# A deeper gather ring, the last attention's weights in PSUM, and the router attention's scores one step ahead

**Profiler page.** The page is one execution under the profiler, slowest core; times in us unless marked ns, Lnnn a source line. Parts: engine busy times, 40 slices in busy tenths (PEclk is TensorE's granted clock), DMA queues, the critical chain, the costliest instruction groups (busy, mean ns, idle before and its releaser), DMA issues. The chain is left out here.

```text
span 5273.8 us, 71065 instructions
## 1 busy us (share of the span) xinstructions
PE 3329.6 (63%) x17311; PEld 2491.2 (47%) x17312; DVE 3021.7 (57%) x7505; ACT 1600.5 (30%) x2745; POOL 2053.0 (39%) x1895
## 2 busy tenths in 40 slices
PE   0440045698797694376761699868345567777677
PEld 0430045587686584254550244357234445555555
DVE  8886667687687555133435754442445555555563
ACT  0233034476575121133330454322101222222221
POOL 1136300200100352656551100025377877777662
PEclk9999999899898796587885899979677788888899
DMA  0311135452552322211123554422343333333241
GB/s 32 74 19 44 15 130 217 165 157 84 188 157 74 109 63 89 88 33 28 32 39 115 195 175 155 166 91 65 123 96 88 89 88 88 82 82 85 78 76 29
DMA packets 316878, 501.31 MB, mean 95 GB/s; under 512 B 143110, under 2 KB 231501, under 8 KB 314664
## 3 DMA queue, kind: packets, MB, share of 16 engines
q1 hardware_dynamic: 188710, 259.82, 15.8%
q0 software_dynamic: 83888, 189.73, 13.9%
q10 hardware_dynamic: 44114, 50.05, 2.8%
HBM read 367.16 MB, written 137.50 MB: 96 GB/s over the span
## 5 line engine op out<-in xcount | busy, mean ns | idle before, releaser
L2394 POOL DMA_INDIRECT l3a_got<-rows,l3a_idx x832 | 994.4, 1195 | 352.8 <-issue 255.2
L2470 PE MATMUL ps<-l3a_v,ident 128*128 x2032 | 602.5, 461 | 470.5 <-DVEq L2597 348.2
L2470 PEld LDWEIGHTS ps<-l3a_v,ident 128*128 128x128 f32 x2032 | 458.8, 231 | 611.4 <-issue 515.3
L1660 PE MATMUL ps<-l0a_all_rows,l0a_w 128*128 128x257 f32 x2500 | 561.2, 385 | 39.2 <-DVE l0a_w L1769 38.1
L1660 PEld LDWEIGHTS ps<-l0a_all_rows,l0a_w 128*128 128x128 f32 x2500 | 474.8, 192 | 126.3 <-issue 55.8
L2832 POOL DMA_INDIRECT l1a_got<-rows,l1a_idx x352 | 351.0, 997 | 254.2 <-DVEq L3034 133.5
L2070 PE MATMUL ps<-l2a_table,l2a_count 128*128 128x512 bf16 x1875 | 409.3, 381 | 38.7 <-ACT l2a_count L1995 38.7
L2420 ACT ACT_TABLE_LOAD x90 | 115.5, 1283 | 754.1 <-issue 388.1
L2855 PE MATMUL ps<-xt,l1w_w 128*128 x640 | 226.2, 502 | 170.2 <-issue 77.0
L2070 PEld LDWEIGHTS ps<-l2a_table,l2a_count 128*128 128x128 bf16 x1875 | 183.9, 98 | 264.4 <-issue 46.5
L2591 DVE TENSOR_TENSOR l3a_v<-l3a_got,l3a_p_kept x127 | 291.5, 2296 | 1.5 <-issue 1.2
(11 more groups left out here) (1015 smaller groups left out, 6453.6 us busy)
## 6 DMA issues: line engine op xcount, KB each, us to landing
l0a_held<-counts SPq DMA_DIRECT2D x130, 640.0 KB
counts<-count_held SPq DMA_DIRECT2D x13, 3200.0 KB
l2a_held<-counts SPq DMA_DIRECT2D x65, 640.0 KB
l3a_got<-rows,l3a_idx POOLq DMA_INDIRECT x832
l_y<-l1a_y_sb ACTq DMA_DIRECT2D x20, 640.0 KB
l2a_table<-rows SPq DMA_DIRECT2D x16, 640.0 KB, 5.2
l2a_state<-l1a_fresh ACTq DMA_DIRECT2D x1, 9984.0 KB
l2a_seen<-l2a_state POOLq DMA_DIRECT2D x12, 768.0 KB, 6.0
```

The lines of the kernel that those rows point to most:

```text
L1660: ins = pe.matmul(sums_of(n, k, D + 1), w[:, at, k * P:(k + 1) * P], all_rows[:, at, 1:RW], start=(at == 0), stop=(at == HI - 1))
L2394: pool.indirect_dma_start(out=got[:, at:at + RW], out_offset=None, in_=rows[:, :], in_offset=bass.IndirectOffsetOnAxis(ap=idx[:, a, k:k + ...
L2470: ins = pe.matmul(totals, c.ident[:, :], rows_now[:, k, :, :].rearrange("p h d -> p (h d)"), start=(k == 0), stop=(k == ADDED - 1))
```

**Old kernel.**

| What | Value |
|---|---|
| Median of 3 runs | 5281.09 us (5267.52 to 5287.58) |
| The profiled execution's own time | 5275.35 us |
| Its span | 5273.8 us |
| Busy in the span: TensorE, VectorE, ScalarE, GpSimd | 3329.6, 3021.7, 1600.5, 2053.0 us |
| Gathers of the last attention (832) | 994.4 us busy, mean 1195 ns; 352.8 us idle before them |
| Gathers of the router's attention (352) | 351.0 us busy, mean 997 ns; 254.2 us idle before them |
| Large multiply of the last attention (127) | 291.5 us busy, mean 2296 ns |

**Computes.**

```python
# router of the second feed-forward layer
e = leaky_relu(a_src[src] + a_dst[dst], 0.2)
ee = exp(e - segment_max(e, dst)[dst])
alpha = ee / (segment_sum(ee, dst)[dst] + 1e-16)
agg = segment_sum(h[src] * alpha[:, :, None], dst)       # [M, 4, 4]
# last graph layer
h = einsum('nf,fhd->nhd', x, W)                          # [3125, 8, 32]
e = leaky_relu(a_src[src] + a_dst[dst], 0.2)
e_exp = exp(e - segment_max(e, dst)[dst])
alpha = e_exp / (segment_sum(e_exp, dst)[dst] + 1e-16)
out = relu(segment_sum(h[src] * alpha[:, :, None], dst).reshape(N, -1) + bias)
# last feed-forward layer: the two best of 8 experts per token, gelu
```

**Change tried.** The ring of both attentions has six buffers in place of four. In the last attention the exponentials go to one PSUM bank, where a pair of buffers in SBUF took them by turns; so ScalarE waits until the multiply of the octet before has read the bank, the column with the factor for older sums is copied out, and the gather buffer is given back right behind the multiply. In the router's attention scores are formed one octet ahead of the values, with the exponentials in two SBUF buffers by turns, and the gather buffer is given back behind the multiply.

```diff
-RING = 4
+RING = 6
...
 # last attention
-        p_kept = sb("p_kept", [P, 2, SLOTS + 1, H])
+        older = sb("older", [P, H])
...
+        p = ps[:, 7, 0:(SLOTS + 1) * H].rearrange("p (s h) -> p s h", h=H)
...
-                def weights(o):
+                def weights():
                     act.wait_ge(shifted, 1)
                     act.sem_clear(shifted)
-                    act.activation(kept(o), d[:, :, :], ACT.Exp).then_inc(exped, 1)
+                    act.wait_ge(released, 1)
+                    act.sem_clear(released)
+                    act.activation(p, d[:, :, :], ACT.Exp).then_inc(exped, 1)
...
-                def values_of(o, opening, closing):
+                def values_of(o, opening, closing, shared=False):
                     rows_now = weighed_rows(o)
...
-                    weight = kept(o)
+                    weight = p[:, 0:SLOTS, :]
+                    if not opening:
+                        ch.add(dve.tensor_copy(older[:, :], p[:, SLOTS, :]))
                     ch.add(dve.tensor_copy(rows_now[:, :, :, DH], weight))
                     ch.add(dve.tensor_tensor(rows_now[:, :, :, 0:DH], buffer(o)[:, :, 0:D].rearrange("p s (h d) -> p s h d", h=H),
                                              weight.unsqueeze(3).broadcast_to([P, SLOTS, H, DH]), ALU.mult))
                     ch.join()
+                    dve.sem_inc(released, 1)
+                    if not shared:
+                        dve.sem_inc(freed, 1)
                     if not opening:
                         add_sums()
-                        ch(dve.tensor_tensor(acc[:, :, :], acc[:, :, :], spread(kept_last(o), DH + 1), ALU.mult))
+                        ch(dve.tensor_tensor(acc[:, :, :], acc[:, :, :], spread(older[:, :], DH + 1), ALU.mult))
                     dve.sem_inc(valued, 1)
...
 # router's attention
-                    def edges(o, row):
-                        ch.restart()
+                    def scores_of(o, row, opening):
...
+                        if not opening:
+                            dve.wait_ge(exped, 1)
+                            dve.sem_clear(exped)
                         ch(dve.tensor_tensor(d[:, :, :], e[:, :, :], top[:, :].unsqueeze(1).broadcast_to([P, SLOTS + 1, H]), ALU.subtract))
                         dve.sem_inc(shifted, 1)
                         ch(dve.tensor_copy(e[:, SLOTS, :], top[:, :]))
-                        dve.wait_ge(weighed, 1)
-                        dve.sem_clear(weighed)
+                    def values_of(o, closing):
+                        if closing:
+                            dve.wait_ge(exped, 1)
+                            dve.sem_clear(exped)
...
                         ch.join()
+                        if not closing:
+                            dve.sem_inc(freed, 1)
...
-                    edges(begins // SLOTS, begins % SLOTS)
+                    first, last = begins // SLOTS, ends // SLOTS
+                    scores_of(first, begins % SLOTS, True)
                     beside()
-                    with dve.Fori(begins // SLOTS + 1, ends // SLOTS + 1) as o:
-                        dve.sem_inc(freed, 1)
-                        edges(o, closing_row(ends, o))
+                    with dve.Fori(first + 1, last + 1) as o:
+                        ch.restart()
+                        scores_of(o, closing_row(ends, o), False)
+                        values_of(o - 1, False)
+                    ch.restart()
+                    values_of(last, True)
```

More of the change, by code:

```diff
@@ L2299, in attend_heads_beside_experts @@
         gathered = [sem(f"got_{a}") for a in range(RING)]
-        shifted, exped, freed, valued, summed = (sem(n) for n in ("shifted", "exped", "freed", "valued", "summed"))
+        shifted, exped, released, freed, valued, summed = (sem(n) for n in ("shifted", "exped", "released", "freed", "valued", "summed"))
         blank, blank_in = sem("blank"), sem("blank_in")
-        p_kept = sb("p_kept", [P, 2, SLOTS + 1, H])
+        older = sb("older", [P, H])
         varied, rooted, normed, flipped, turned = (sem(n) for n in ("varied", "rooted", "normed", "flipped", "turned"))
@@ L2412, in _ @@
                 act.wait_ge(weights_in, 16 * n_loads)
-                kept = lambda o: p_kept[:, bass.ds(o % 2, 1), :, :].rearrange("p o s h -> p (o s) h")
-                def weights(o):
+                def weights():
                     act.wait_ge(shifted, 1)
                     act.sem_clear(shifted)
-                    act.activation(kept(o), d[:, :, :], ACT.Exp).then_inc(exped, 1)
+                    act.wait_ge(released, 1)
+                    act.sem_clear(released)
+                    act.activation(p, d[:, :, :], ACT.Exp).then_inc(exped, 1)
                 def tile(t, begins, ends, at):
                     first, last = begins // SLOTS, ends // SLOTS
-                    weights(first)
-                    weights(first + 1)
+                    weights()
+                    weights()
                     at(0)
                     with act.Fori(first + 2, last + 1) as o:
-                        weights(o)
+                        weights()
                     at(1)
@@ L2562, in _ @@
                 spread = lambda ap, n: ap.unsqueeze(2).broadcast_to([P, H, n])
-                kept = lambda o: p_kept[:, bass.ds(o % 2, 1), 0:SLOTS, :].rearrange("p o s h -> p (o s) h")
-                kept_last = lambda o: p_kept[:, bass.ds(o % 2, 1), SLOTS, :].rearrange("p o h -> p (o h)")
                 def scores_of(t, o, row, opening):
@@ L2624, in tile @@
                     values_of(last - 1, False, None)
-                    dve.sem_inc(freed, 1)
                     ch.restart()
-                    values_of(last, False, 1)
+                    values_of(last, False, 1, shared=True)
                     ch.restart()
@@ L2767, in attend_beside_experts @@
         blank, blank_in = sem("blank"), sem("blank_in")
-        e, d, p = (sb(n, [P, SLOTS + 1, H]) for n in ("e", "d", "p"))
+        e, d = (sb(n, [P, SLOTS + 1, H]) for n in ("e", "d"))
+        p_kept = sb("p_kept", [P, 2, SLOTS + 1, H])
         v = sb("v", [P, SLOTS, VW])
@@ L2781, in attend_beside_experts @@
         warmed, warm = sb("warmed", [P, 1]), sem("warm")
-        shifted, weighed, closed, kept, placed = (sem(n) for n in ("shifted", "weighed", "closed", "kept", "placed"))
+        shifted, exped, closed, kept, placed = (sem(n) for n in ("shifted", "exped", "closed", "kept", "placed"))
         product, hidden, used, emptied, y_out = (sem(n) for n in ("product", "hidden", "used", "emptied", "y_out"))
@@ L2786, in attend_beside_experts, with weights @@
         y_rows = y.rearrange("e r d -> (e r) d")
+        def weights(o, lo, hi):
+            return p_kept[:, bass.ds(o % 2, 1), lo:hi, :].rearrange("p o s h -> p (o s) h")
         def buffer(o, lo, hi):
@@ L2890, in attend_tile, with exponentials @@
                 def attend_tile(t, at):
-                    def exponentials():
+                    def exponentials(o):
                         act.wait_ge(shifted, 1)
                         act.sem_clear(shifted)
-                        act.activation(p[:, :, :], d[:, :, :], ACT.Exp).then_inc(weighed, 1)
+                        act.activation(weights(o, 0, SLOTS + 1), d[:, :, :], ACT.Exp).then_inc(exped, 1)
                     begins, ends = stream.bounds(act, t)
-                    exponentials()
+                    exponentials(begins // SLOTS)
                     at(0)
                     with act.Fori(begins // SLOTS + 1, ends // SLOTS + 1) as o:
-                        exponentials()
+                        exponentials(o)
                     at(1)
@@ L3015, in edges @@
                         ch(dve.tensor_copy(e[:, SLOTS, :], top[:, :]))
-                        dve.wait_ge(weighed, 1)
-                        dve.sem_clear(weighed)
+                    def values_of(o, closing):
+                        if closing:
+                            dve.wait_ge(exped, 1)
+                            dve.sem_clear(exped)
+                        mine, older = weights(o, 0, SLOTS), weights(o, SLOTS, SLOTS + 1).rearrange("p s h -> p (s h)")
                         ch.add(dve.tensor_tensor(v[:, :, :].rearrange("p s (h d) -> p s h d", h=H),
                                                  buffer(o, 0, VW).rearrange("p s (h d) -> p s h d", h=H),
-                                                 p[:, 0:SLOTS, :].unsqueeze(3).broadcast_to([P, SLOTS, H, DH]), ALU.mult))
-                        ch.add(dve.tensor_tensor(by_head(acc), by_head(acc), spread(p[:, SLOTS, :]), ALU.mult))
+                                                 mine.unsqueeze(3).broadcast_to([P, SLOTS, H, DH]), ALU.mult))
+                        ch.add(dve.tensor_tensor(by_head(acc), by_head(acc), spread(older), ALU.mult))
                         ch.join()
-                        ch.add(dve.tensor_tensor(p[:, SLOTS, :], p[:, SLOTS, :], den, ALU.mult))
+                        if not closing:
```

(4 more changed lines are left out.)

**Outcome.** The edit cost 8.8% of the run time.

The changed kernel takes 5743.12 us (median of 8 runs, 5724.44 to 5748.84), the kernel before 5280.44 us beside it (8 runs): a ratio of 1.0876, 95% interval 1.086 to 1.0891. It is slower by 463 us. The profiled execution has a span of 5756.7 us, against 5273.8.

What follows compares the result with a forecast made beforehand. TensorE's experts were to set the router's pace, VectorE's and TensorE's serial chain the last attention's: 5281 - 55 (router's) - 73 (last) = 5153 us, 8 times in 10 between 5060 and 5235; faster by over 0.5% 0.87.

Steps and rivals of the forecast that it cites:

- The stall of gathers beside the multiply would go: Last attention: with weights in PSUM, most of GpSimd's gather stall beside the large multiply, 832 x 0.195 = 162 us, goes.
- So only waits for rows come back, about 100 us: Last attention: VectorE's and TensorE's serial chain nearly fills a late tile of about 50 us, so gain about 100 us.
- forecast to give 73 us: Last attention: about 100 us of waits for rows, less 15 us of copies and 12 us of tile-end waits.
- Two more buffers take up waits for buffers: Router's attention: two more take up pieces up to 11.2 us of 133.5 us; last attention: deeper ring removes most buffer waits.
- The router's attention would give 55 us, because scores go a step ahead: Router's attention: of 133.5 us waits for buffers and 56.4 us for exponentials, less than half is gained, 55 us.
- The strongest way to slower: exponentials exposed behind the single bank, 5422 us: Last attention: table load and exponential exposed at all 127 octets, waits for rows unchanged: 5281 + 196 - 55; slower 0.05.
- Small costs: Last attention: copy per octet about 15 us, tile-end bank waits about 12 us, four more octets at the end nothing.

Runs made afterwards that it cites:

- both pauses that were tried: Changed kernel, after each octet's gathers in the last attention GpSimd either waits for their rows to land (5369.68 us) or fills 1536 unused elements per partition (5340.44 us).

**Why the prediction was wrong.**

The main cause of the measured loss: with the weights in PSUM, the large multiply no longer stalls GpSimd's gathers, so these run back to back, and once such a run has lasted some 11 us, completions of TensorE's matmuls are held back, mostly until GpSimd runs out of buffers and the gathers pause. (Of the sums that ended 10.8 us or more into a run, 30 of 31 completed 4.2 to 38.8 us late; all 45 that ended in its first 6.4 us completed within 0.8 us.) VectorE's add of TensorE's sums waited 766.4 us in the last attention where it had waited 180.1. Putting the weights back in SBUF alone brought the kernel from 5743 to 5379 us; leaving them in PSUM and adding a 1.4 us fill by GpSimd behind each octet's eight gathers, which is more work, brought it to 5340 us (the kernel before took 5302 us beside these two).

- *The stall of gathers beside the multiply would go.* Right, in mechanism and size: the mean gather fell from 1195 to 999 ns, 163 us of 832. The Trainium skill, "SBUF — State Buffer", section "SBUF: two separate sides", says that a VectorE operation with two SBUF inputs and a GpSimd operation that reads SBUF lock each other out for a whole instruction; the trace agrees, with 2.15 us for a gather beside the multiply from SBUF, and 1.00 us beside the one that reads PSUM.
- *So only waits for rows come back, about 100 us.* This is the step that failed. I took the stall for pure loss, since GpSimd's time was all that it was seen to cost. It was also the only regular pause in the gathers, and without a pause TensorE's completions came late, a wait that the sum of the forecast doesn't have. The waits for rows did fall, from 131 us to 37, and the stage, forecast to give 73 us, took 455 us more.
- *Two more buffers take up waits for buffers.* GpSimd's waits for buffers in the last attention rose from 97.6 to 657.0 us, because VectorE itself stood still. With four buffers and the rest of the change the kernel took 5719 us: the depth is not the cause, and without a pause it isn't a gain.
- *The router's attention would give 55 us, because scores go a step ahead.* It lost 37 us, and again TensorE's completions are the reason: VectorE's waits for the experts' outputs rose from 48 us to 145 (sums of all the releasers shown of that eviction). With GpSimd's pause there as well, the stage fell from 618 us to 532, 53 us below the kernel before. So the gain had the size that I forecast, but only with a pause that the forecast doesn't have; what the pause alone would give the kernel before was not run. There, too, TensorE's completions came late in this stage, where no large multiply stalls the gathers (997 ns in the mean): by the semaphore records, those that end a pass of an expert's outputs came 123 us late in all before the change (20 of them, the worst 29.6 us), 178 us after it, and 11 us with the pause (17 recorded). So the 53 us can't be put down to the new order of scores.
- *The strongest way to slower: exponentials exposed behind the single bank, 5422 us.* The direction was the measured one and the mechanism was not: VectorE waited 14.4 us for exponentials in the whole stage, against 10.4 before. The range ended at 5235 us, 508 us short.
- *Small costs.* The added copy (0.16 us in the timeline, put at 0.15) was no factor. The four more octets gathered at the end, put at nothing, seem to have been one (one profiled run of each): with six buffers the last wait for sums runs behind them and the stores, and lasts 44.7 us; with four buffers, and so without those four, it lasted 22.7.

What stays open: which part of the hardware holds the completion. The runs show the condition (a long run of gathers without a pause) and the cure (both pauses that were tried), not the path; and since matmul ends are modelled, they don't tell a completion that is held from a last matmul that itself ends late. Why five of the 33 updates that came more than 3 us late came while gathers still ran is open too. It isn't settled either what share of the 77 us by which the kernel with weights in SBUF and six buffers stays behind the kernel before belongs to each of its other edits; the router's stage was 33 to 37 us longer than before with six buffers and no pause there, and 21 us longer with four (2158.0 to 2763.0 us).

**What to carry to other kernels.**

An engine's stall can do a service: before a stall is taken away, look at what comes through in it, here by asking when waits for another engine end relative to the gathers. Where indirect gathers run beside TensorE work whose completion another engine waits for, compare the modelled end of the last matmul with the start of its waiter; if they lie many microseconds apart and the gathers have no gap, try a short pause per group of gathers. Here 1.4 us of fill behind every eight gathers was worth far more than it cost: with it in both stages this change is a gain of 1%, where without it it is a loss of 8.8%. What the pause would do for the kernel before was not run.

**What the runs showed of the hardware.**

TensorE's completion can come long after its matmul. In the changed kernel one came 19.6 us after the modelled end, 14 us into a run of 24 gathers at 1.30 us from start to start (4304.43 to 4334.38 us), while a sum that ended 5 us into the same run held nobody up. The longest wait for sums, 44.7 us, lay behind 24 gathers and 17 indirect stores. A gap of 3.43 us between two starts was enough to let it through. PSUM traffic alone isn't the reason: the same bank with the same traffic showed 766.4 us of waits without a pause and 223.9 with one. ScalarE's and VectorE's updates were seen to pass in the same stretch: ScalarE began its table load at 4318.15 us, right behind the multiply of VectorE that ended at 4317.99, and its exponential of 4319.45 us completed at 4319.69 by the semaphore records.

The Trainium skill, "Perfetto Trace Analysis", section "Tensor Engine Instruction (MATMUL, LD_WEIGHTS)", says that a matmul's profiled end is an estimate and that its semaphore update is pushed only when PSUM has acknowledged all its writes. The trace agrees that the two can lie apart, by 19.6 us here, and shows nothing of the acknowledgement itself.

The page "SBUF — State Buffer" of the Trainium skill, section "Who interferes with whom", says that PE and ACT never wait on anyone. Whether the matmuls themselves wait, no run here shows, as their ends are modelled; but whoever waits for TensorE's completion did wait on the gathers, 766.4 us in the stage, and for that the measurement decides.
